# A Mamba-2 layer on eight cores: dt chain moved to GpSimd, gates two quads ahead, first weights in halves, products grouped by width

### Which function is being tuned?

```python
xn = _layernorm(x)
proj = xn @ in_proj_w.T                       # gate 8192, hBC 8192 + 2*8*128, dt 128
gate, hBC, dt = jnp.split(proj, [INTER, INTER + CONV_DIM], axis=-1)
hBC = silu(causal_conv(hBC, conv_w, K=4) + conv_b)
hs, Bx, Cx = jnp.split(hBC, [INTER, INTER + G * N], axis=-1)
dt = jax.nn.softplus(dt + dt_bias)
A_dt = -jnp.exp(A_log) * dt                   # per head, cumulative sums within chunks of 128
...
Gm = jnp.einsum('bclhn,bcshn->bclsh', Cc, Bc) # products of C and B
M = Gm * jnp.exp(segsum(A_dt))
Y = M @ (hs * dt) + (contribution of earlier chunks) + D * hs
xg = Y * silu(gate)
s = (rms_norm_by_group(xg) * norm_weight) @ out_proj_w.T
out = x + s * silu(ffn(xn))                   # ffn: dense 512x512 plus a routed low-rank part
```

### What was edited?

The elementwise work of the dt chain goes to GpSimd, step by step with a wait after each; VectorE keeps the minimum and the two scans. The bias of dt is added on ScalarE. The gate of quad q+2 is projected in step q, and that of quad 1 in the last quad of B and C; banks and waits follow. The first block of weights is loaded in two halves, the first ahead of params. TensorE turns the tables after tile 13 instead of tile 9, and the products of B and C run all wide ones first.

```diff
 def project(pe, s, t):
     n, jj = divmod(t, QT)
-    if jj == 0:
+    if t == 0:
+        pe.wait_ge(s.first_in, 16)
+    elif jj == 0 or t == QT // 2:
         pe.wait_ge(s.w_in[n % NW], 16 * (n // NW + 1))
...
                 sp.dma_start(wdt_s[:], w_dt).then_inc(wdt_in, 16)
+                sp.dma_start(s.w_raw[0][:, :, 0:QW // 2], w_bc[0, :, :, 0:QW // 2]).then_inc(s.first_in, 16)
                 sp.dma_start(s.params[:], params).then_inc(params_in, 16)
-                load_item(0)
+                sp.dma_start(s.w_raw[0][:, :, QW // 2:QW], w_bc[0, :, :, QW // 2:QW]).then_inc(s.w_in[0], 16)
                 load_item(1)
...
                 load_item(7)
+                load_gate(3)
...
-                    if q + NG <= NQ:
-                        load_gate(q + NG)
+                    if q + NG + 1 <= NQ:
+                        load_gate(q + NG + 1)
...
+                pool.wait_ge(act_step, 4)
+                step_of(pool.tensor_scalar(w1[:], u[:], 1.0, None, ALU.add))
+                assert done == P_W
+                step_of(pool.tensor_scalar(az[:], w1[:], -1.0, None, ALU.add))
+                step_of(pool.tensor_tensor(az[:], az[:], u[:], ALU.subtract))
+                pool.wait_ge(act_step, 5)
+                step_of(pool.tensor_scalar(step[:], z[:], 0.0, None, ALU.max))
+                pool.wait_ge(act_step, 7)
+                step_of(pool.tensor_tensor(az[:], az[:], inv_w[:], ALU.mult))
+                step_of(pool.tensor_tensor(az[:], lw[:], az[:], ALU.subtract))
+                step_of(pool.tensor_tensor(dth[:], step[:], az[:], ALU.add))
+                assert done == P_DT
+                step_of(pool.tensor_scalar(step[:], dth[:], s.a_neg[:], STEP_FLOOR, ALU.mult, ALU.max))
+                step_of(pool.tensor_scalar(grid[:], step[:], GRID_MAGIC, None, ALU.add))
+                step_of(pool.tensor_scalar(grid[:], grid[:], -GRID_MAGIC, None, ALU.add))
+                step_of(pool.tensor_tensor(step[:], step[:], grid[:], ALU.subtract))
+                assert done == P_STEP
                 pool.wait_ge(v, V_SUMS)
+                step_of(pool.tensor_tensor(cs_own[:], z[:, own], w1[:, own], ALU.add))
+                assert done == P_CS
...
+                assert done == P_LAST
...
+                assert done == P_TOTAL
...
+                assert done == P_WPREV
...
                 for t in range(4):
                     first_tap(act, s, t)
                 act.wait_ge(ra_psum, 1)
                 act.activation(hra[:], RAB[:, 0:RA], ACT.Copy).then_inc(ra_copied, 1)
-                act.wait_ge(v, V_CS)
-                act.activation(cs_own[:], cs_own[:], ACT.Exp).then_inc(act_step, 1)
                 first_tap(act, s, 4)
                 first_tap(act, s, 5)
-                act.wait_ge(v, V_LAST)
+                first_tap(act, s, 6)
+                act.wait_ge(pool_step, P_CS)
+                act.activation(cs_own[:], cs_own[:], ACT.Exp).then_inc(act_step, 1)
+                first_tap(act, s, 7)
+                act.wait_ge(pool_step, P_LAST)
                 act.activation(u[:, 0:REACH], az[:, 0:REACH], ACT.Exp, scale=-1.0).then_inc(act_step, 1)
...
                 act.preload_act_table_set(SILU_SET)
-                first_tap(act, s, 6)
-                first_tap(act, s, 7)
...
-                    sgate(q + 1)
+                    sgate(q + 2)
...
                     for jj in range(QT):
                         j = n * QT + jj
+                        pe.matmul(bank[4][:, jj * P:(jj + 1) * P], b_ch[:, j, REACH:PAIR], s.c_t[:, j, :], start=True, stop=True)
+                    for jj in range(QT):
+                        j = n * QT + jj
                         cols = slice(jj * P, (jj + 1) * P)
-                        pe.matmul(bank[4][:, cols], b_ch[:, j, REACH:PAIR], s.c_t[:, j, :], start=True, stop=True)
                         rows = slice(REACH - reach(j), REACH)
                         mm = pe.matmul(bank[7][rows, cols], b_ch[:, j, rows], s.c_t[:, j, :], start=True, stop=True)
...
                 for t in range(2 * QT, BC_TILES):
                     project(pe, s, t)
-                    if t == 2 * QT + 1:
+                    if t >= 3 * QT:
+                        gate(1, t - 3 * QT)
+                    if t == BC_TILES - 3:
                         turn_tables()
...
-                        gate(q + 1, j)
+                        gate(q + 2, j)
```

More of the change, by code:

```diff
@@ L292, in cores_program @@
         early_in = sem("early_in")
+        s.first_in = sem("first_in")
         mask_in, rows_in, parts_out = sem("mask_in"), sem("rows_in"), sem("parts_out")
@@ L298, in cores_program @@
             sem("xt_dve"))
-        dt_psum, v, act_step = sem("dt_psum"), sem("setup_vector_step"), sem("setup_act_step")
+        dt_psum, v, act_step, pool_step = sem("dt_psum"), sem("setup_vector_step"), sem("setup_act_step"), sem("setup_pool_step")
         tab_turned, tab_copied, total_turned, flag_made = sem("tab_turned"), sem("tab_copied"), sem("total_turned"), sem("flag_made")
@@ L333, in cores_program @@
         TURNED, HMIX, BASE = bank[6], bank[6][:, 0:P], bank[6]
-        SS = bank[2][:, 0:NP]
-        V_Z, V_W, V_DT, V_SUMS, V_CS, V_LAST, V_TOTAL, V_WPREV = 1, 2, 6, 14, 15, 18, 20, 21
+        SS = bank[3][:, 0:NP]
+        V_SUMS = 4
+        P_W, P_DT, P_STEP, P_CS, P_LAST, P_TOTAL, P_WPREV = 1, 7, 11, 12, 15, 18, 19
         ORDER = [*range(W0), W0 + 2, W0, W0 + 3, W1, *range(W0 + 4, NQ)]
@@ L347, in out_bank @@
         def out_bank(m):
-            return GATES[1] if m == NP - 1 else OUT
+            return GATES[0] if m == NP - 1 else OUT
         def zn_at(q):
@@ L513, in part_step, with step_of @@
                     pool.wait_ge(parts_step, steps)
-                pool.wait_ge(v, V_SUMS)
+                own, before, end, far = slice(REACH, PAIR), slice(0, REACH), slice(REACH - 1, REACH), slice(FAR - 1, FAR)
+                done = 0
+                def step_of(ins):
+                    nonlocal done
+                    done += 1
+                    ins.then_inc(pool_step, 1)
+                    pool.wait_ge(pool_step, done)
+                pool.wait_ge(act_step, 4)
+                step_of(pool.tensor_scalar(w1[:], u[:], 1.0, None, ALU.add))
@@ new lines, in _ @@
+                pool.wait_ge(v, V_SUMS)
+                step_of(pool.tensor_tensor(cs_own[:], z[:, own], w1[:, own], ALU.add))
+                assert done == P_CS
+                step_of(pool.tensor_scalar(az[:, before], z[:, before], z[:, end], None, ALU.subtract))
+                step_of(pool.tensor_scalar(lw[:, before], w1[:, before], w1[:, end], None, ALU.subtract))
+                step_of(pool.tensor_tensor(az[:, before], az[:, before], lw[:, before], ALU.add))
+                assert done == P_LAST
@@ new lines, in _ @@
+                step_of(pool.tensor_tensor(total[:, 0:1], z[:, far], w1[:, far], ALU.add))
+                step_of(pool.tensor_tensor(total[:, 0:1], total[:, 0:1], ident[:, HEAD0:HEAD0 + 1], ALU.mult))
+                step_of(pool.tensor_tensor(total[:, 0:1], total[:, 0:1], az[:, far], ALU.subtract))
+                assert done == P_TOTAL
+                pool.wait_ge(act_step, 9)
+                step_of(pool.tensor_tensor(u[:, before], u[:, before], dth[:, before], ALU.mult))
+                assert done == P_WPREV
@@ L572, in _ @@
                     act.activation(s.xt[:, k, :], bank[TURN0 + k][:, 0:WIN], ACT.Copy).then_inc(xt_act, 1)
-                act.wait_ge(v, V_Z)
-                act.activation(az[:], z[:], ACT.Abs).then_inc(act_step, 1)
+                act.wait_ge(dt_psum, 1)
+                act.activation(az[:], DT[:, HALO:WIN], ACT.Abs, bias=s.dtb).then_inc(act_step, 1)
                 act.wait_ge(act_step, 3)
                 act.activation(u[:], az[:], ACT.Exp, scale=-1.0).then_inc(act_step, 1)
-                act.wait_ge(v, V_W)
+                act.activation(z[:], DT[:, HALO:WIN], ACT.Identity, bias=s.dtb).then_inc(act_step, 1)
+                act.wait_ge(pool_step, P_W)
                 act.activation(lw[:], w1[:], ACT.Ln).then_inc(act_step, 1)
-                act.wait_ge(act_step, 5)
+                act.wait_ge(act_step, 6)
                 act.activation(inv_w[:], lw[:], ACT.Exp, scale=-1.0).then_inc(act_step, 1)
@@ L633, in _ @@
                         sgate(0)
-                    if t == 4:
+                    if t == 10:
                         for dst, src, scale in ((s.dt_own[:], TAB[:, 0:P], 1.0),
@@ L639, in _ @@
                             act.activation(dst, src, ACT.Copy, scale=scale).then_inc(tab_copied, 1)
-                    if t == 6:
+                    if t == 12:
                         act.wait_ge(parts_step, 2 * NPART * 2 - 2)
                         act.activation(nparts[:], parts[:], ACT.Copy, scale=-1.0).then_inc(parts_made, 1)
+                sgate(1)
                 for q in range(STEPS):
@@ L744, in after_last @@
                     dve.wait_ge(v, done)
[L746 to L770, removed]
```

(47 more changed lines are left out.)

### Where does the old version spend its time?

The page is one execution under the profiler, slowest core; times in us unless marked ns, Lnnn a source line. Parts: engine busy times, 40 slices in busy tenths (PEclk is TensorE's granted clock), DMA queues, the critical chain, the costliest instruction groups (busy, mean ns, idle before and its releaser), DMA issues.

```text
span 239.7 us, 4080 instructions; the slowest of 8 cores (238.0 to 239.7 us)
## 1 busy us (share of the span) xinstructions
PE 225.0 (94%) x1498; PEld 186.0 (78%) x1498; DVE 143.6 (60%) x367; ACT 99.6 (42%) x195; POOL 80.0 (33%) x101
## 2 busy tenths in 40 slices
PE   0769998999999999999999999999999999999993
PEld 0569997897999788788896968978879696965440
DVE  2339988645977164537197653868489672736332
ACT  2333567253443254555940270323632643362320
POOL 7201400309356716230001046055725246172300
PEclk9979999999999999999999999999999999999999
DMA  2999889999999999795939548596969560403501
GB/s 82 264 308 332 271 227 340 347 317 345 340 332 324 340 358 350 264 338 187 355 126 316 212 161 324 175 320 226 357 238 334 213 246 3 175 23 152 180 8 46
DMA packets 11319, 59.05 MB, mean 246 GB/s; under 512 B 3000, under 2 KB 3512, under 8 KB 4508
## 3 DMA queue, kind: packets, MB, share of 16 engines
q1 hardware_dynamic: 11292, 58.72, 71.7%
HBM read 57.73 MB, written 0.66 MB: 244 GB/s over the span
## 4 chain that ended last, share of the span: by engine, by line
PE 87%; DVE 6%; DMA 5%; SPq 0%; ACT 0%; issue 0%
PE bank L172 29%; PE bank L1135 23%; PE bank L1011 23%; DMA w_raw<-in_w_bc 3%; DVE acc L194 3%; PE bank L1106 2%; PE bank L1192 1%; DMA zn<-in_x_win 1%; PE bank L1121 1%; PE bank L1039 1%; PE bank L1041 1%; PE bank L1099 1%; PE bank L1078 1%; PE bank L1057 1%; PE bank L1047 1%; PE bank L1087 0%
## 5 line engine op out<-in xcount | busy, mean ns | idle before, releaser
L194 DVE SCALAR_TENSOR_TENSOR acc<-bank,params,acc 128x128 f32<-128x128 f32 (+2 forms) x240 | 84.0, 357 | 45.8 <-ACT acc L182 40.1
L172 PE MATMUL bank<-xt,w_raw 128*128 128x131 f32 (+2 forms) x640 | 89.9, 287 | 3.2 <-DMA w_raw<-in_w_bc 2.0
L172 PEld LDWEIGHTS bank<-xt,w_raw 128*128 128x128 f32 x640 | 83.0, 193 | 10.6 <-issue 5.7
L182 ACT ACTIVATE acc<-bank,params 128x128 f32<-128x128 f32 (+2 forms) x80 | 37.0, 463 | 90.8 <-PE bank L172 90.2
L1011 PE MATMUL bank<-xt,g_raw 128*128 128x128 f32 x512 | 67.5, 275 | 0.0
L1011 PEld LDWEIGHTS bank<-xt,g_raw 128*128 128x128 f32 x512 | 62.6, 192 | 0.0
L1135 PE MATMUL bank<-o_raw,zn 128*128 128x512 f32 x128 | 58.1, 598 | 0.0
L547 POOL TENSOR_TENSOR z_t<-hs,sg 128x512 f32<-128x512 f32 x14 | 17.8, 1269 | 79.4 <-issue 45.1
L1135 PEld LDWEIGHTS bank<-o_raw,zn 128*128 128x128 f32 x128 | 23.2, 190 | 23.4 <-issue 23.4
L539 POOL TENSOR_TENSOR sg<-sg,coef 128x512 f32<-128x512 f32 x14 | 17.8, 1271 | 31.4 <-ACT sg L605 21.7
L904 DVE TENSOR_REDUCE s<-sq 128x128 f32<-128x512 f32 x16 | 16.7, 1047 | 5.7 <-POOL sq L557 5.5
(11 more groups left out here) (172 smaller groups left out, 148.6 us busy)
## 6 DMA issues: line engine op xcount, KB each, us to landing
g_raw<-in_w_gate SPq DMA_DIRECT2D x16, 1024.0 KB, 11.1
w_raw<-in_w_hs SPq DMA_DIRECT2D x16, 1024.0 KB, 9.1
o_raw<-in_w SPq DMA_DIRECT2D x16, 1024.0 KB, 8.3
w_raw<-in_w_bc SPq DMA_DIRECT2D x4, 1024.0 KB, 13.7
g_raw<-in_w_base SPq DMA_DIRECT2D x1, 1024.0 KB, 6.1
wra_s<-in_w_ra SPq DMA_DIRECT2D x1, 272.0 KB, 11.8
zn<-in_x_win SPq DMA_DIRECT2D x1, 256.0 KB, 3.1
zn<-in_w_dt SPq DMA_DIRECT2D x1, 256.0 KB, 3.1
```

The lines of the kernel that those rows point to most:

```text
L172: mm = pe.matmul(to, s.w_raw[n % NW][:, k, jj * P:(jj + 1) * P], s.xt[:, k, WIN - width:WIN], start=(k == 0), stop=(k == KD - 1))
L182: act.activation(s.acc[:, t % NACC, columns(t)], slot(s, t)[:, KC - 1:KC - 1 + n], ACT.Identity, bias=s.taps[:, t, KC:NTAP], scale=s.taps[ ...
L194: dve.scalar_tensor_tensor(out=a, in0=slot(s, t)[:, k:k + n], scalar=s.taps[:, t, k:k + 1], in1=a, op0=ALU.mult, op1=ALU.add).then_inc(s.c ...
```

### How fast was the old version?

| | |
|---|---|
| time, median of 3 (range) | 242.3 us (241.75 to 244.47) |
| profiled execution, its own time | 241.42 us |
| its span, slowest core | 239.7 us |
| TensorE busy | 225.0 us, 94% |
| VectorE, ScalarE, GpSimd busy | 143.6, 99.6, 80.0 us |
| chain that ended last | PE 87%, DVE 6%, DMA 5% |

### Did it help?

Change in run time: +1.1%.

The kernel got slower: 244.93 us (median) against 241.82 us before. The ratio is 1.0114, with a 95% interval of 1.0093 to 1.0134, so about 2.8 us were lost. The profiled execution took 246.3 us; its cores' spans are 239.9 to 244.6 us (before: 238.0 to 239.7).

What follows compares the result with a forecast made beforehand. From about 20 us on TensorE was taken to bound the kernel, busy in 94% of the span. Gains of 0.4 + 1.5 + 1.3 less 0.2 made 3.0 us off 242.3, so 239.3 us, range 237.0 to 241.6.

Steps and rivals of the forecast that it cites:

- The step that failed first: Start: params queues behind 512 KB, lands near 10.1 us at roughly 290 GB/s; dt matmuls end near 13.4 instead of 11.9 us.
- the stretch at half clock: Near the start: a stretch with TensorE at half clock, which the prediction said stays; no gain counted.
- Half a block early: First weights: half a block should be there by 10 us; 0.4 us counted of TensorE's wait of about 2 us.
- The B and C stage: End of the B and C stage: less dt work on VectorE and quad 1's gates as filling give 1.5 us back.
- a wait at this place: B and C stage: ScalarE's table load ahead of tap 8 keeps about 0.8 us of idle time.
- The products: Products of B and C: grouped by width, each half saves 0.4 to 0.9 us, 1.3 us together.
- The end: Last steps of the kernel: two steps without gates may cost 0.2 us.
- The way in which I thought the kernel might become slower: Between taps 6 and 8: ScalarE waits for GpSimd's late serial chain of some 20 small steps; kernel takes 243.5 us.

### Why was the prediction wrong?

The forecast was 239.3 us, faster by 3.0 us; the kernel became 2.8 us slower, a ratio of 1.0114.

**The main cause.** The change puts 512 KB of weights ahead of params in the queue. ScalarE's first instruction in that stage waits for params, and the copies of xt, on which all of TensorE's work depends, stand behind it. Params landed at 11.8 us instead of 7.9 us (medians of the cores), the dt matmuls started at 12.7 instead of 8.8 us, and the first projection started at 15.8 instead of 13.35 us. With that one part of the change put into the old kernel, it took 244.27 us against 242.32 us, a ratio of 1.0086: three quarters of the loss. With the order of these two loads put back and all else kept, the ratio fell from 1.0114 to 1.004. With the order of loads kept and the copies put ahead of that first instruction on ScalarE, the dt matmuls started at 8.7 to 9.1 us though params landed at 10.4 to 13.5.

**The step that failed first.** The prediction saw this very chain, and priced it as bytes over bandwidth: 512 KB at 290 GB/s, so params near 10.1 us and the dt matmuls done at 13.4 us. The load landed 1.7 us later than that in the median core and 3.7 us later in the slowest, and the slowest sets the time. The trace of the kernel before already spoke against the sum: on its slowest core the first weight block, 1 MB, took 8.3 us from issue to landing and landed 5.5 us after params, right ahead of it. That is 191 GB/s and not 290; at this rate 512 KB would have put params near 11.1 us (an estimate). The queue moved 290 GB/s, but part of that was the blocks issued behind. The Trainium skill, "DMA: Bandwidth & Descriptors", section "Why a DMA increments its semaphore by 16 and not by 1", says that a DMA runs on up to 16 engines that finish independently, and that the semaphore counts them; so a transfer lands with its slowest engine. The trace agrees, for it holds the time of each of the sixteen increments. Those of params came within 0.3 to 0.8 us of each other on every core before, and within 1.4 to 4.0 us in the change: on the slowest core the first at 9.8, the middle ones at 10.4, the last at 13.8 us. In the median of the cores the middle of the sixteen came at 10.5 us and the last at 11.8. So the sum was near the middle engine, 0.4 us too low; what it left out is the wait for the last of them, 1.3 us in the median core and 3.4 in the slowest. Why one engine falls so far behind is open.

**What came with it.** The first four tiles took 7.2 us to the fifth's start instead of 6.2 us on core 3, which had a mean granted clock of 0.998 and 0.999. Matmuls of the first tile start 0.38 or 0.19 us apart, and in the change the fast pace came later: at 16.7 to 18.6 us on the eight cores, before at 10.4 to 13.7 us on seven of them. In the change it thus came inside the first tile, which took 2.8 us on core 3 from its start to the next tile's instead of 1.6 (1.6 on five of the eight cores). It isn't a loss everywhere: on cores 1 and 5 before, the first tile was slow too (2.7 and 3.1 us), and in the change it took 2.5 and 1.8. The prediction also let the stretch at half clock at 15 to 17 us stay. It was one core's, 14.4 to 17.8 us on core 1, and was gone there; the change had one on core 5, from 38.7 to 42.1 us, 1.5 us after a wait of 1.69 us. The other seven cores had the same wait and no such stretch.

**Half a block early.** I counted 0.4 us for it. With the damage to params undone, the first projection started at 13.1 us instead of 13.35, close to that. But the block in two pieces passed more slowly (from 8 to 12 us the loads ran at 217 GB/s, with the block whole at 281, before at 286), and the next block, that of the gates, came later: all eight cores waited 0.2 to 1.9 us for it, where three had waited 0.2 to 0.7 us. The gain at the start was lost again there; this is read from the traces, and no pair of times tests it.

**The B and C stage.** I expected 1.5 us back from VectorE's relief and from the gates of quad 1 as filling. From the fifth projection on, 0.4 us came. The idle time didn't go, it moved: before, TensorE stood 0.40 and 0.85 us for taps on most cores; now it stood 1.69 us in one piece for a tap of tile 8, on all eight. I had named a wait at this place and put it at 0.8 us. Core 1 of the change shows what the tap waited for, first ScalarE, then GpSimd:

```profile
31.28 0.28 ACT L641 ACTIVATE tokens<-tokens 128x96 f32<-128x96 f32 x1 [0.66 <-POOL tokens L554]
31.47 0.19 ACT L643 ACTIVATE route_ex<-route_ex 128x8 f32<-128x8 f32 x1
31.68 1.28 ACT L644 ACT_TABLE_LOAD   x1
32.98 0.26 ACT L211 ACTIVATE b_ch<-acc 128x64 f32<-128x64 f32 x1
33.14 0.45 ACT L213 ACTIVATE b_ch<-acc 128x320 f32<-128x320 f32 x1
33.69 0.81 ACT L185 ACTIVATE acc<-bank,params 128x128 f32<-128x128 f32 x2
```

```profile
29.07 0.45 POOL L550 TENSOR_TENSOR cs_own<-tokens 128x128 f32<-128x128 f32 x1 [2.89 <-DVE tokens L806]
```

The tap came at 33.69 us, behind a table load of 1.28 us, two Silus and an exponential that waited for the last of four GpSimd steps of 0.4 to 0.5 us each. But GpSimd's eleven long steps ahead of these (0.66 to 1.04 us each, over 224 columns) were not on that path: GpSimd had been idle 2.89 us, waiting for VectorE's second scan, and the two scans started at 27.80 us, as soon as VectorE had done the taps of tile 5. So moving other work off VectorE left the path to that tap as it was: the taps of tile 5, the scans, four steps on GpSimd, the exponentials and the table load. No run moves one of these alone.

**The products.** Forecast 1.3 us, found 1.56: 2.51 and 2.82 us became 1.89 and 1.88. This step was right, though it took for a pair of products what is one product of two matmul instructions. The Trainium skill, "TensorEngine Tiling (Array Packing)", section "Key Properties", says that a change of tiling mode drains TensorE, and the rows agree as far as they go: in turn with products of 32 rows, a narrow product took 0.34 and a wide one 0.42 us, grouped they took 0.22 to 0.25. The one narrow product of 96 rows took 0.22 us even in turn. The drain itself is in no row.

**The end.** I allowed 0.2 us for two steps without gates; they lost 1.5. The gate work of step 14 had covered ScalarE's two table loads and the root between them. With it gone, the first tap of quad 15 came late and TensorE stood 1.27 us. With the root replaced by a copy (which leaves out the root of one pair of quads), and so without the loads, the stretch from the first projection of quad 14 to the output of quad 12 took 11.40 us instead of 12.77, and the wait was on no core. The Trainium skill, "ScalarE: Activation LUTs", section "What ACT_TABLE_LOAD costs", gives about 1283 ns for the load, and the profile's mean is 1283 ns. The section adds about 1380 ns of drain to each switch; here the root began 1.29 us after the start of the load ahead of it, so the measurement decides and no drain is seen.

Taken together on core 3: 3.2 lost at the start, 0.4 and 1.5 gained, 1.5 lost at the end, 2.9 us in all within 0.1. The rest of the change, forecast to be worth 2.6 us, is worth 0.4 us by these pieces. With the first block whole and behind params again and the rest kept, the kernel was once 1.2 us ahead of the old one and once 0.5 behind, at a granted clock of 0.90 to 0.97, so its exact worth stays open. The way in which I thought the kernel might become slower was GpSimd's serial chain holding the taps back by more than all gains. That isn't what made the loss: the wait of 1.69 us stands in place of 0.40 and 0.85 us before, and GpSimd was itself waiting for VectorE.

### What carries over to other kernels?

Before you put a load ahead of another, look for who waits for the other, and what stands behind that waiter on its engine: here it was an instruction of 0.2 us that nobody needed early. Price the landing of a load by the issue-to-landing times of like loads in the same stretch (8.3 us for this block, where 1 MB at 290 GB/s would be 3.6), go by the last of its sixteen increments and not by the middle one, and take the slowest core. And work that is moved away from a stage may have been the cover of something: list what the other engines do in the stage that is left bare.

### What was unexpected of the hardware?

- One block of 1 MB in one transfer or in two: the queue's engines were equally busy from 8 to 12 us (shares of 0.95 and 0.97 on core 0), but moved 281 or 217 GB/s in the mean of the cores. With the first half ahead of params it made little difference whether the pieces were of 1 KB (204 GB/s) or of 4 KB (218 GB/s). Why is open.
- The same load landed 3.2 us apart on the eight cores when a half block of 512 KB stood ahead of it (10.6 to 13.8 us), and 0.7 us apart without it (7.7 to 8.4 us). Within one core its sixteen increments came up to 4.0 us apart, without the half block at most 0.8.
- Matmuls of 227 columns started 0.38 or 0.19 us apart, and the windows print a granted clock of 1.00 for both. The first record of the clock begins where the fast pace begins (18.3 us on core 3 of the change), so ahead of it the printed 1.00 stands for no record.
